# Five staging tiles instead of four behind the expert slots of chunks 1 to 4

## The diff under test

`NSTG` becomes 5. So in chunks 1 to 4 the eviction of a slot waits for the scatter of five slots back instead of four; chunk 0 keeps eight tiles. The fifth tile takes 1,664 bytes per partition behind the fourth, so the tiles of the read-back and the bias tiles move up by as much. Six small tables of the routing (`idx`, `dst`, `tab`, `wid`, `gs`, `eh`) move into the last 768 bytes of the 4 KB gap in front of the weight ring; `ident` stays at the end of SBUF.

```diff
--- before.py
+++ after.py
@@ -39,7 +39,7 @@
 CAST_FROM = [4, 4, 3, 3, 3]
 CAST = [(c, e) for c in range(NC) for e in range(CAST_FROM[c], NE)]
 PIECES = [(c, e, h) for c, e in CAST for h in range(2)]
-NSTG = 4
+NSTG = 5
 NG = 4
 OWN = 10
 OWN_SLOTS = [3, 5, 8, 10, 13, 15]
@@ -142,15 +142,18 @@
         self.ring = sb("ring", [128, 8 * RS], U8, self.RB)
         E = B + 200 * K
         self.oh = sb("oh", [128, 2 * NTO, 128], BF16, E)
+        Z = E + 6656
+        GAP = B + 72 * K
         self.stg = [sb(f"stg{i}", [128, 416], F32, E + 1664 * i) for i in range(NSTG)]
-        Z = E + 1664 * NSTG
-        GAP = B + 72 * K
-        self.stg0 = self.stg + [sb(f"stg{NSTG + i}", [128, 416], F32, Z + 3328 + 1664 * i) for i in range(4)]
-        self.xc = [sb("xc0", [128, 2, 416], F32, Z), sb("xc1", [128, 2, 416], F32, GAP)]
-        self.y0 = sb("y0", [128, 2, 416], F32, Z + 3328)
-        self.y1 = sb("y1", [128, 2, 416], F32, Z + 2 * 3328)
-        EB = Z + 3 * 3328
-        self.eb = [sb(f"eb{i}", [128, 416], BF16, EB + 832 * i) for i in range(2)]
+        P = E + 1664 * NSTG
+        self.stg0 = self.stg + [sb(f"stg{NSTG + i}", [128, 416], F32, P + 3328 + 1664 * i) for i in range(3)]
+        self.xc = [sb("xc0", [128, 2, 416], F32, P), sb("xc1", [128, 2, 416], F32, GAP)]
+        self.y0 = sb("y0", [128, 2, 416], F32, P + 3328)
+        self.y1 = sb("y1", [128, 2, 416], F32, P + 2 * 3328)
+        EB = Z + 9984
+        P += 3 * 3328
+        self.eb = [sb(f"eb{i}", [128, 416], BF16, P + 832 * i) for i in range(2)]
+        P += 1664
         self.own = [[sb(f"own{i}_{k}", [128, 2, 416], F32, B + (10 * K) * i + 3328 * k) for k in range(3)]
                     for i in range((NC - 1) * NG - OWN)]
         self.fin = [[sb(f"fin{g}_{k}", [128, 2, 384], F32,
@@ -167,7 +170,7 @@
 
         self.small = {}
         pack(E + 4096, Z, [("hot", [128, 2 * NTO, 3, NS], BF16)])
-        pack(GAP, GAP + 4096, [("hotg", [128, 2 * NTO, 3, NS], BF16)])
+        pack(GAP, GAP + 3328, [("hotg", [128, 2 * NTO, 3, NS], BF16)])
         pack(Z, EB, [
             ("iota_f", [128, 128], BF16), ("iota_p", [128, 1], F32), ("ones", [128, 128], F32),
             ("bcol", [128, 48], F32), ("stat", [128, NTA, 2], F32), ("std", [128, NTA], F32),
@@ -194,8 +197,9 @@
             ("early", [128, NE], F32), ("wrow", [128, NE], F32), ("skip", [128, 2, NE], F32), ("ends", [128, NE], F32),
         ])
         pack(EB, EB + 1664, [("te", [128, 2 * NE, NE], F32), ("qm", [128, 2 * NTO, NE], F32)])
-        pack(EB + 1664, nc.sbuf_usable_end, [
-            ("ident", [128, 128], BF16), ("idx", [128, NS], U32), ("dst", [128, NS], U32), ("tab", [128, 24], I32),
+        pack(P, nc.sbuf_usable_end, [("ident", [128, 128], BF16)])
+        pack(GAP + 3328, GAP + 4096, [
+            ("idx", [128, NS], U32), ("dst", [128, NS], U32), ("tab", [128, 24], I32),
             ("wid", [128, 2, NE], U32), ("gs", [128, NS], F32), ("eh", [128, NS], BF16),
         ])
```

## The program it belongs to

```python
x = x + attn(layernorm(x))                      # k, v, q, rope, output projection
xf = layernorm(x).reshape(-1, 2048)
logits = xf @ gate_w.T
top_w, top_i = top_k(logits, 2)
gates = zeros((T, 8)); gates[t, top_i] = softmax(top_w)
y = einsum('td,edo->eto', xf, expert_w) + expert_b[:, None, :]
x = x + einsum('te,eto->to', gates, y)
```

## The kernel as it stood

| what | before |
|---|---|
| median of 3 runs | 1231.93 us (1229.19 to 1232.54) |
| the profiled execution | 1231.47 us, span of its slowest core 1229.9 us |
| spans of the eight cores | 1217.4 to 1229.9 us |
| TensorE (PE) matmuls busy | 1084.7 us, 88% of the span |
| ScalarE (ACT) busy | 304.6 us, 25% |
| GpSimd (POOL) busy | 237.3 us, 19% |
| software DMA queue q0 (GpSimd's) | 131.58 MB, 66.4% of 16 engines' span |
| chain that ended last | PE 58%, DMA 29%, issue 4%, ACT 3% |

### One profiled run, no edit

One profiled execution on the slowest core, in us unless ns is written; L12 is line 12 of the kernel. 1 busy time (PEld: TensorE's weight loads), 2 busy tenths in 40 slices (PEclk: granted clock), 3 DMA queues, 4 the chain that ended last, 5 costly groups with the idle time before them and its releaser, 6 DMA issues.

```text
span 1229.9 us, 17646 instructions; the slowest of 8 cores (1217.4 to 1229.9 us)
## 1 busy us (share of the span) xinstructions
PE 1084.7 (88%) x5963; PEld 550.9 (45%) x5963; DVE 399.8 (33%) x860; ACT 304.6 (25%) x360; POOL 237.3 (19%) x292
## 2 busy tenths in 40 slices
PE   1999999999999999999899994798999598797792
PEld 1444444444444444444344442565555254353461
DVE  5465323323844444531036666211001001000123
ACT  4666424442000000121123432332212111111220
POOL 2000110000011010001000000554333233424332
PEclk9999999999999999999999997899999799899896
DMA  9998999999999999999979996999799998998996
GB/s 238 253 245 152 143 126 145 129 122 147 140 123 142 122 145 125 137 166 148 129 223 202 235 175 254 292 221 223 246 218 259 292 191 238 317 220 225 311 327 220
DMA packets 59313, 244.94 MB, mean 199 GB/s; under 512 B 11749, under 2 KB 22129, under 8 KB 50400
## 3 DMA queue, kind: packets, MB, share of 16 engines
q0 software_dynamic: 30272, 131.58, 66.4%
q1 hardware_dynamic: 24928, 75.53, 19.6%
q10 hardware_dynamic: 4032, 36.70, 9.3%
HBM read 358.24 MB, written 83.62 MB: 359 GB/s over the span
## 4 chain that ended last, share of the span: by engine, by line
PE 58%; DMA 29%; issue 4%; ACT 3%; POOL 2%; DVE 2%; DVEq 1%; POOLq 0%; ACTq 0%; SPq 0%
PE ps L336 43%; DMA yd<-stg,dst 15%; PE ps L384 7%; DMA xg<-x2d,idx 6%; PE ps L503 3%; DMA wr<-w_q 3%; PE ptr L503 2%; DMA ring<-e_wb 2%; DMA xs<-x_all 2%; POOL yd L1232 1%; PE psm L503 1%; ACT stg L675 1%; DMA bo<-b_o 1%; DMA ring<-e_w,wid 1%; PE ptr L398 1%
## 5 line engine op out<-in xcount | busy, mean ns | idle before, releaser
L336 PE MATMUL ps<-xlnT,wr 128*128 128x512 bf16 x2560 | 561.3, 382 | 14.7 <-ACT xlnT L550 7.6
L336 PEld LDWEIGHTS ps<-xlnT,wr 128*128 128x128 bf16 x2560 | 250.8, 98 | 320.5 <-issue 26.4
L503 PE MATMUL ps<-ring,xg 128*128 x1264 | 238.5, 343 | 21.8 <-DMA ring<-e_w,wid 10.1
L503 PEld LDWEIGHTS ps<-ring,xg 128*128 128x128 bf16 x1264 | 124.9, 100 | 119.8 <-issue 31.8
L1232 POOL DMA_INDIRECT yd<-stg,dst x115 | 116.5, 1013 | 248.1 <-ACT stg L675 230.5
L384 PE MATMUL ps<-wo,yT 128*128 128x512 bf16 x512 | 114.2, 381 | 1.2 <-ACT yT L621 1.2
L675 ACT ACTIVATE stg<-ps,gs 128x416 f32<-128x416 f32 (+1 forms) x79 | 47.1, 601 | 185.0 <-DMA yd<-stg,dst 166.5
L1087 DVE TENSOR_TENSOR xc<-xc,y 128x832 f32<-128x832 f32 x10 | 10.2, 1025 | 250.9 <-DMA y<-yd 250.9
L503 PE MATMUL ptr<-ring,xg 128*128 x384 | 74.3, 349 | 18.2 <-DMA ring<-e_w,wid 18.2
L805 DVE SCALAR_TENSOR_TENSOR pb<-ps,bcol,kT 128x512 bf16<-128x512 f32 x64 | 47.9, 750 | 110.6 <-PE ps L336 110.6
L384 PEld LDWEIGHTS ps<-wo,yT 128*128 128x128 bf16 x512 | 49.0, 98 | 57.9 <-issue 2.8
(11 more groups left out here) (182 smaller groups left out, 719.4 us busy)
## 6 DMA issues: line engine op xcount, KB each, us to landing
e_wb<-e_w POOLq DMA_DIRECT2D x36, 832.0 KB, 39.5
ring<-e_wb ACTq DMA_DIRECT2D x16, 1664.0 KB, 13.0
xs<-x_all SPq DMA_DIRECT2D x16, 1024.0 KB, 13.9
y<-yd SPq DMA_DIRECT2D x20, 416.0 KB, 16.4
wr<-w_k POOLq DMA_DIRECT2D x16, 512.0 KB, 36.8
wr<-w_v POOLq DMA_DIRECT2D x16, 512.0 KB, 30.6
wo<-w_o POOLq DMA_DIRECT2D x4, 2048.0 KB, 62.9
wr<-w_q POOLq DMA_DIRECT2D x16, 512.0 KB, 34.3
```

Source lines behind the costliest of these rows:

```text
L336: mm = te.matmul(ps[:, :], self.wr[w_buf(seq)][:, dc, :], xh[:, dc, lo:lo + CH], start=(dc == 0), stop=(dc == ND - 1))
L503: te.matmul(ps[:, 0:W], self.xg[j][:, dc * 128:(dc + 1) * 128], self.ring[:, bass.ds(v - self.RB, W * 2)].bitcast(BF16), start=(dc == 0), ...
```

## Expected

From about 885 us, TensorE and the DMA engines behind it were taken to share the limit. One slot of 3 us at three chunk ends made 9 us, cut to 6 for the DMA: 1226 us, range 1219 to 1235 us.

## On the chip

Change in run time: +0.49%.

| | before | after |
|---|---|---|
| median of all runs beside each other | 1233.48 us (22 runs) | 1241.05 us (22 runs) |
| ratio of after to before | | 1.0049, 95% interval 1.003 to 1.0068 |
| profiled execution, span of its slowest core | 1231.47, 1229.9 us | 1237.59, 1235.9 us |
| mean over the eight cores' spans in that execution | 1224.3 us | 1227.0 us |

What follows compares the result with a forecast made beforehand.

Steps and rivals of the forecast that it cites:

- what the fifth tile removes: Ring of staging tiles, chunks 1 to 4: an eviction waits for the scatter five slots back, worth about 3 us per chunk end.
- this gain comes at all three chunk ends: Chunk ends 1 to 2, 2 to 3, 3 to 4: about one slot, 3 us, gained at each, 9 us if nothing answers.
- a load issued sooner lands sooner: Chunk ends: late weight loads start late behind evictions and scatters, so TensorE waits; one wait less gains about 3 us each.
- The sum: Three chunk ends: 3 us each, 9 us, of which two thirds, 6 us, were taken; no added bytes or instructions.
- busy DMA engines: DMA share 0.98 from 910 to 976 us, 0.76 from 1120 to 1141 us: takes part back, leaving 6 of 9 us.
- a 22 us load: End of the chain before: last load, issued at 1141.43 us behind an eviction, landed 22.09 us later, releasing the last matmuls.
- one group: Chunk ends: late weight loads, all issued in program order behind evictions and scatters, start late and make TensorE wait.
- The other side: Chunk ends: fifth scatter precedes a weight load in a full queue, landings a few us later, 1237 us; slower by over 0.3%: 0.13.
- 3.1 us a slot: Ring of four staging tiles: with a median landing of 12.3 us it passes one slot in 3.1 us, no faster than TensorE.

## Afterwards

### Why the prediction was wrong

**The main cause.** The kernel got slower (ratio 1.0049) because the fifth staging tile let ScalarE run ahead at each chunk's end, and behind its evictions in the same program stand four weight loads of 1,536 to 1,664 KB each, for experts 4 to 7 of the next chunk. The first three now leave within 2 us of each other, and two loads that TensorE needs before them, GpSimd's for experts 2 and 3, share the DMA engines with them. At the last chunk change GpSimd's load for expert 3 took 20.3 us to land and not 9.8 (mean of four cores), TensorE's wait for it rose from 0.1 to 4.1 us (mean of eight cores), and the last chunk took 82.8 us on TensorE and not 76.7. Sending only these four loads early, with four tiles, gave a ratio of 1.0042 (1.0007 to 1.0078), and the mean span of the eight cores rose from 1222.2 to 1228.9 us. Holding them back in part with five tiles gave 1.0023 (0.9994 to 1.0052) and a mean span of 1222.9 us, where the change had 1228.1, and holding them back behind expert 2's load 1.000 (0.9967 to 1.0032) and 1222.8 us beside 1223.8 for the kernel before.

**Right: what the fifth tile removes.** The prediction said that evictions would wait less, worth about one slot of 3 us at a chunk end. ScalarE waited for scatters 49 to 62 times per core before and 31 to 40 times after. Chunk 2 became 2.9 us shorter, though with GpSimd's load of expert 0 issued three slots later little of this gain was kept (89.4 us, 90.1 before), so that its size is uncertain.

**Wrong: that this gain comes at all three chunk ends, and that a load issued sooner lands sooner.** This was the step that failed. The sum had 3 us at each of the three, 9 us, cut to 6 for busy DMA engines; measured were 2.9 us gained, then 1.1 and 6.1 us lost, 4.3 us to the bad. The chain of before ended in a 22 us load that ScalarE had issued late, and the prediction took it for a load that should leave earlier. It is the load for expert 7, which TensorE first waits for at the ninth slot of a chunk, behind those of all the others. That it and ScalarE's loads for experts 5 and 6 left late was what left more of the DMA engines to experts 2 and 3. The weight loads were treated as one group, issued in program order behind the evictions and scatters, though two queues issue them and they moved differently: ScalarE's second and third by 8 to 10 us at the last chunk change, GpSimd's last by 2.

**Why the first change gained and the last lost.** At the end of chunk 1 ScalarE's second load left 4.9 us behind TensorE's end already before, and GpSimd's load for expert 3 was slow already: 18.8 us on four cores, 20.0 with the change. There was little to spoil. At the end of chunk 2 that load went from 13.7 to 20.2 us. At the end of chunk 3 the second had left at 9.6 us, and all of that was lost. The kernel before bears this out without any edit: over four cores and three chunk ends the load for expert 3 took 17.8 us on the mean where ScalarE's second load had left before it, and 9.0 us where it had not. That this ordering explains the difference between the chunks is still read from traces; no run changed the loads at one chunk end alone.

**Not in the sum: the clock.** TensorE's granted clock fell with the waits. In the change, on core 0 between 1143 and 1149 us it was 0.50, that is 1.2 GHz, and a slot that takes 2.76 us at 2.4 GHz took 5.28 us. After the second wait (4.02 us) the next slot took 4.23 us, where before the second wait was 0.74 us and the slot took 2.76 us. The stretches of after on core 0, granted clock third from the end:

```profile
1143.00:1149.00 6.00, 4.21 (x14) 2.07 (x15) 0.00 (x0) 0.58 (x1) 0.00 (x0) 0.50 1.02 328
1149.00:1154.00 5.00, 1.38 (x5) 0.34 (x3) 0.00 (x0) 0.00 (x0) 0.98 (x1) 0.84 0.99 337
1154.00:1160.00 6.00, 5.60 (x26) 3.06 (x27) 2.05 (x2) 1.63 (x3) 2.06 (x2) 0.72 0.86 332
```

An estimate for the mean of the cores: a slot of the last chunk takes 2.76 us at full clock, 23 of them 63.5 us. Chunk 4 of 82.8 us less 63.5 and less 14.8 of waits leaves 4.5 us for slow slots; before, 76.7 less 63.5 less 10.5 leaves 2.7. So of the 6.1 us about 1.8 are clock and 4.3 are waits.

**The other side.** The prediction named as the strongest way to a slower kernel that the fifth scatter gets ahead of a weight load in a full queue, with 1237 us. The time came out close to that (median 1241.05 us), but by other transfers: sending ScalarE's loads early with only four scatters in flight was as slow. A small part of the fifth scatter itself is not excluded, since no run had it in the queue with ScalarE's loads leaving exactly as before.

**Why nothing is left when the loads are put right.** With ScalarE's loads held behind expert 2's, five tiles took as long as four. TensorE then waited for those loads instead: 7.0 to 8.6 us in each of the last three chunks, where before had at most 1.4. Besides, the scatters' median landing went from 11.2 to 13.6 us with the change. Four tiles at 11.2 us pass a slot in 2.8 us, five at 13.6 us in 2.7 us, so the ring of tiles became hardly any faster. (The prediction's 3.1 us a slot came from 12.3 us, the median of all transfers that touch `yd` and not of the scatters alone.) Which of the two keeps the gain from showing was not tested.

**With the notes.** The Trainium skill, page "DMA: Bandwidth & Descriptors", section "Queues, rings and completion order", says that each DMA engine goes round the queues that have work for it, a packet at a time. By that rule a load gets a smaller part of the engines while other queues have work too, whoever needs it first. The trace agrees: GpSimd's load for expert 3 slowed from 9.8 to 20.3 us when ScalarE's queue got its loads earlier; the rounds themselves are not visible in it.

### What to carry to other kernels

Before a wait is taken away, list what stands behind it in the same engine's program: a wait for a buffer can be the only thing that holds back a large, unurgent transfer while an urgent one is on another queue. Where the DMA engines are near a share of 1.0, sort the transfers by when they are needed, and ask of each one that leaves sooner whose landing it delays; here one more buffer bought mostly longer landings (13.6 us for a scatter after 11.2). And look at each stage's end on all cores: here the last chunk lost 6.1 us on the mean, and the waits of the slowest core alone did not show it.

### What the runs showed of the hardware that was not expected

The sum of TensorE's waits told little of the time: 44.6 us on the slowest core before and 45.5 us after, in spans 6.0 us apart. A part of the difference is the clock. On core 0 at the last chunk change two waits of 10.0 and 4.0 us in a row slowed two slots (5.28 and 4.23 us in place of 2.76, at a granted clock of 0.50 from 1143 to 1149 us and 0.72 from 1154 to 1160 us), where before a wait of 13.8 us followed by one of 0.74 us slowed only one (4.18 us). And two kernels whose staging, loads and bytes are alike but for addresses gave ratios of 1.0025 and 0.9994 against the same kernel before, so that differences of a quarter of a per cent are at the edge of what twelve runs can tell here.
